# Second attention: turned maxima and outputs move from the query scores' ring and VectorE to the key scores' ring and ScalarE

**Profiler page.** The page is one execution under the profiler, slowest core; times in us unless marked ns, Lnnn a source line. Parts: engine busy times, 40 slices in busy tenths (PEclk is TensorE's granted clock), DMA queues, the critical chain, the costliest instruction groups (busy, mean ns, idle before and its releaser), DMA issues. The chain is left out here.

```text
span 3125.9 us, 65727 instructions
## 1 busy us (share of the span) xinstructions
PE 2827.6 (90%) x26519; PEld 1517.1 (49%) x26520; DVE 2630.9 (84%) x3704; ACT 1919.0 (61%) x3446; POOL 663.6 (21%) x1035
## 2 busy tenths in 40 slices
PE   4888899882799999999999999999989999999987
PEld 3555555551243334333334333333356666666655
DVE  4888888876999999999999999999757787778667
ACT  2555555541388888888888888888844343433335
POOL 1343333342232222100000000000023333333300
PEclk9999999995699999999999999999999999999999
DMA  2233333326221323221122222110322221243247
GB/s 72 64 93 93 91 95 95 89 68 139 52 36 24 56 56 54 56 54 22 39 56 56 54 56 54 18 43 22 100 66 75 79 78 50 79 145 97 98 133 258
DMA packets 254883, 231.71 MB, mean 74 GB/s; under 512 B 62189, under 2 KB 237293, under 8 KB 254317
## 3 DMA queue, kind: packets, MB, share of 16 engines
q1 hardware_dynamic: 238200, 193.91, 24.5%
q0 software_dynamic: 16384, 33.64, 3.5%
HBM read 125.78 MB, written 101.07 MB: 73 GB/s over the span
## 5 line engine op out<-in xcount | busy, mean ns | idle before, releaser
L1812 ACT ACTIVATE at_ex<-at_so 128x512 f32<-128x512 f32 (+1 forms) x2304 | 1181.5, 576 | 331.0 <-PE at_so L1645 160.7
L1850 DVE TENSOR_REDUCE at_best<-at_p 128x2 f32<-128x1024 f32 (+3 forms) x1280 | 1280.9, 1058 | 95.5 <-PE at_p L1665 67.9
L1684 PE MATMUL at_so<-at_qs,at_ks 50*128 50x512 f16 (+3 forms) x2560 | 721.5, 351 | 11.7 <-ACT at_ex L1812 6.6
L1665 PE MATMUL at_p<-at_ks,at_qs 48*128 48x512 f16 (+3 forms) x2560 | 673.4, 357 | 57.0 <-DVE at_best L1850 54.6
L1755 PE MATMUL at_so<-at_ex,at_vs 128*32 128x256 f32 (+2 forms) x8704 | 695.8, 392 | 0.0
L2069 ACT ACTIVATE e_hh<-e_hb,e_b1act,e_shrink 128x512 f16<-128x512 f32 x256 | 199.1, 778 | 390.1 <-PE e_hb L2006 390.1
L1684 PEld LDWEIGHTS at_so<-at_qs,at_ks 50*128 50x128 f16 x2560 | 186.0, 93 | 469.1 <-ACT at_ex L1812 407.7
L1318 POOL DMA_INDIRECT e_xg<-s_xn,e_token x128 | 123.3, 964 | 1228.8 <-DVE e_token L1313 1049.4
L2035 PE MATMUL e_ob<-e_w2h,e_hh 128*128 128x256 f16 x1024 | 279.5, 273 | 12.4 <-DVE e_hl L2144 12.3
L1755 PEld LDWEIGHTS at_so<-at_ex,at_vs 128*32 128x32 f32 x8704 | 171.7, 108 | 226.4 <-issue 113.6
L2037 PE MATMUL e_ob<-e_w2h,e_hl 128*128 128x256 f16 x1024 | 279.2, 273 | 0.0
(11 more groups left out here) (280 smaller groups left out, 4236.4 us busy)
## 6 DMA issues: line engine op xcount, KB each, us to landing
s_v<-a_v SPq DMA_DIRECT2D x64, 256.0 KB, 3.0
s_qk<-a_part SPq DMA_DIRECT2D x128, 128.0 KB, 2.4
at_vs<-s_v SPq DMA_DIRECT2D x32, 512.0 KB, 10.6
s_eo<-at_empty SPq DMA_DIRECT2D x16, 1024.0 KB, 7.6
e_w<-w SPq DMA_DIRECT2D x16, 1024.0 KB, 8.9
f_rows<-s_eo SPq DMA_DIRECT2D x32, 512.0 KB, 7.2
at_qs<-s_qk SPq DMA_DIRECT2D x96, 128.0 KB, 4.4
at_ks<-s_qk SPq DMA_DIRECT2D x96, 128.0 KB, 7.2
```

Of the source, the lines that this page charges most:

```text
L1665: last = pe.matmul(out, qs[rows, buf, p, qt * P:(qt + 1) * P], ks[rows, buf, p, ch * SEG:ch * SEG + w], start=True, stop=ch != qc)
L1684: last = pe.matmul(so[:, v % NST, at:at + w], ks[rows, r, p, kt * P:(kt + 1) * P], qs[rows, r, p, q0:q0 + w], start=True, stop=not diag)
L1812: ev.done(act.activation(ex[:, v % NE, 0:width], so[:, v % NST, 0:width], ACT.Exp, scale=exp_scale), "ex")
L1850: last = dve.tensor_reduce(best[:, row:row + PAIRS * TT + 1:PAIRS * TT, ch], p1[:, at % NP1, :, to:to + w], AX, ALU.max)
```

**Old kernel.**

| what | value |
|---|---|
| time, median of 3 runs | 3129.96 us (3125.85 to 3130.57) |
| profiled execution, its own time | 3127.68 us |
| span of the profile | 3125.9 us |
| TensorE busy over the span | 2827.6 us (90%) |
| VectorE busy | 2630.9 us (84%) |
| ScalarE busy | 1919.0 us (61%) |
| GpSimd busy | 663.6 us (21%) |

**Computes.**

```python
def _L1_attn_ref(x, wq, bq, wk, bk, wv, bv, wo, bo):
    ...
    q, k = _apply_rope(q, k, sin, cos)
    att = jnp.einsum('bhtd,bhsd->bhts', q, k) * scale
    att = jnp.where(causal[None, None], att, -jnp.inf)
    att = jax.nn.softmax(att, axis=-1)
    y = jnp.einsum('bhts,bhsd->bhtd', att, v)
    y = y.transpose(0, 2, 1, 3).reshape(B, T, C)
    return jnp.einsum('btc,dc->btd', y, wo) + bo
# feed-forward: top 2 of 8 experts for each token, w1 256x1024, relu, w2 1024x256, biases, gates
```

**Patch.** Turned maxima and outputs take their places in the ring of the key scores, in the order in which TensorE makes them. ScalarE empties them: the maxima by two copies (float32 and float16), the outputs by one copy into `turned`. GpSimd subtracts to get the maxima's low part, and divides the outputs; VectorE keeps the reciprocal. The maxima are turned two half steps after the last query scores of their quarter, not behind the second chunk of the next one. `mT` has two buffers. GpSimd's scatters of the routing table, a loop of 64 at the stage's start before, are set one behind each division and behind one of the low parts of a group. Besides, the experts read their bias without a copy, some semaphores of the experts' sizes are merged, and the final stage's loads are counted for two segments together.

```diff
-        mT = sb("mT", [QROWS, PART, P], F16)
+        mT = sb("mT", [QROWS, 2, PART, P], F16)
+        mfull = sb("mfull", [QROWS, 2, P])
+        turned = sb("turned", [P, 2, SEG])
...
+        TURNED = 4
+        turnings = {}
+        for qc in range(SPB):
+            h = 2 * (ends[qc] + 1) + TURNED
+            turnings.setdefault(h % (2 * NS), []).append(("o", h // (2 * NS), qc))
+        turnings.setdefault(2, []).append(("t", 0, 2))
+        for ahead, qc in ((0, 3), (1, 0), (1, 1)):
+            closed = max(u for u, x in zip(slot_of, run) if x[1:3] == (ahead, qc))
+            turnings.setdefault(closed + 2, []).append(("t", ahead, qc))
+
+        def turned_before(g, u):
+
+            return [(kind, g + by, qc) if kind == "t" else (kind, g - by, qc) for kind, by, qc in turnings.get(u, [])
+                    if (g + by < NGROUPS if kind == "t" else g >= by)]
+
+        turn_after = [len(quarter(0, 0)) + 1, len(quarter(0, 0)) + len(quarter(0, 1)) + 1]
+        ring = {("t", 0, 0): 0, ("t", 0, 1): 1}
+        for g in range(NGROUPS):
+            for u in range(2 * NS):
+                for x in turned_before(g, u) + [("k", g, 2 * u), ("k", g, 2 * u + 1)]:
+                    ring[x] = len(ring)
+        ring["o", NGROUPS - 1, SPB - 1] = len(ring)
...
+        def wait_free(e, x):
+            if ring[x] >= NST:
+                e.wait_ge(ex_taken, ring[x] + 1 - NST)
...
+                def low_part(g, qc):
+                    ev.wait(pool, "mfull", g, qc + 1)
+                    pool.wait_ge(ex_taken, ring["t", g, qc] + 1)
+                    ev.done(pool.tensor_tensor(mT[:, qc % 2, 1], mfull[:, qc % 2], mT[:, qc % 2, 0], ALU.subtract), "mlow")
+
+                def divide(g, qc):
+                    ev.wait(pool, f"y_out{qc % 2}", g, qc // 2)
+                    ev.wait(pool, "rden", g, qc + 1)
+                    sums = turned[:, qc % 2].rearrange("p (t h w) -> p t h w", t=TT, w=HW)
+                    out = yout[:, qc % 2].rearrange("p t (h d) -> p t h d", d=HD)
+                    ev.done(pool.tensor_tensor(out, sums[:, :, :, 0:HD], rden[:, qc % 2].unsqueeze(3).to_broadcast([P, TT, G, HD]),
+                                               ALU.mult), "divided")
+
+                low_part(0, 0)
+                low_part(0, 1)
+                scattering = 0
+                for g in range(NGROUPS):
+                    for u in range(2 * NS):
+                        for kind, of, qc in turned_before(g, u):
+                            (low_part if kind == "t" else divide)(of, qc)
+                            if (kind == "o" or qc == 1) and scattering < NT:
+                                scatter(scattering)
+                                scattering += 1
                 pool.wait_ge(scattered, 16 * TOPK * NT)
...
+                    at_ring = ring["k", g, v]
+                    if i == 0:
+                        wait_free(pe, ("k", g, v))
...
-                def turn_maxima(g, it, n, items, k):
-                    _, ahead, qc = items[k]
-                    at = n + k
-                    if at >= NP1:
-                        ev.wait(pe, "mx", it, at + 1 - NP1)
-                    ev.wait(pe, "neg", g + ahead, qc + 1)
-                    pe.transpose(p1[:, at % NP1, 0, 0:P], negmax[:], ident[:]).then_inc(ev.sem["s1"], 2)
-
-
-                def turn_outputs(g, n, items, k):
-                    _, back, qc = items[k] if k < len(items) else ("o", 0, SPB - 1)
-                    at = n + k
-                    ev.wait(pe, "mx", g, at + 1 - NP1)
-                    if back > g:
-                        last = pe.transpose(p1[:, at % NP1, 0, 0:P], ident[:], ident[:])
-                    else:
-                        ev.wait(pe, "oc", g - back, qc + 1)
-                        for t in range(TT):
-                            cols = slice(t * P, (t + 1) * P)
-                            last = pe.transpose(p1[:, at % NP1, 0, cols], osb[:, qc % 2, cols], ident[:])
-                    last.then_inc(ev.sem["s1"], 2)
+                                last.then_inc(filled, 1)
+
+                def turn_maxima(g, qc):
+                    x = "t", g, qc
+                    ev.wait(pe, "neg", g, qc + 1)
+                    wait_free(pe, x)
+                    pe.transpose(so[:, ring[x] % NST, 0:P], negmax[:], ident[:]).then_inc(st, 1)
+
+
+                def turn_outputs(g, qc):
+                    x = "o", g, qc
+                    ev.wait(pe, "oc", g, qc + 1)
+                    wait_free(pe, x)
+                    for t in range(TT):
+                        cols = slice(t * P, (t + 1) * P)
+                        last = pe.transpose(so[:, ring[x] % NST, cols], osb[:, qc % 2, cols], ident[:])
+                    last.then_inc(st, 1)
...
-                    while due_now and items[due_now[0]][0] != "c":
-                        rows_alone(g, r, use, g, LEAD, items, due_now[0])
-                        due_now = due_now[1:]
+                    for kind, of, qc in turned_before(g, 2 * s + p):
+                        (turn_maxima if kind == "t" else turn_outputs)(of, qc)
...
+                def take_maxima(g, qc):
+                    x = "t", g, qc
+                    src = so[0:QROWS, ring[x] % NST, 0:P]
+                    act.wait_ge(st, ring[x] + 1)
+                    if g > 0 or qc >= 2:
+                        ev.wait(act, f"m_in{qc % 2}", g, G * PART * (qc // 2))
+                    ev.done(act.activation(mfull[:, qc % 2], src, ACT.Copy, scale=1.0 / LIFT), "mfull")
+                    act.activation(mT[:, qc % 2, 0], src, ACT.Copy, scale=1.0 / LIFT).then_inc(ex_taken, 1)
+
+                def take_outputs(g, qc):
+                    x = "o", g, qc
+                    act.wait_ge(st, ring[x] + 1)
+                    if g > 0 or qc >= 2:
+                        ev.wait(act, "divided", g, qc - 1)
+                    act.activation(turned[:, qc % 2], so[:, ring[x] % NST], ACT.Copy).then_inc(ex_taken, 1)
...
+                            if h % PAIRS == 0:
+                                for kind, of, qc in turned_before(g, 2 * s + h // PAIRS):
+                                    (take_maxima if kind == "t" else take_outputs)(of, qc)
+                            if h == 0 and (not first or s >= NE // G):
+                                ev.wait(act, "pv", g, s - NE // G + 1)
                             v = G * s + h
-                            ev.wait(act, "st", g, v + 1)
-                            ev.done(act.activation(ex[:, v % NE, 0:width], so[:, v % NST, 0:width], ACT.Exp, scale=exp_scale), "ex")
+                            at_ring = ring["k", g, v]
+                            act.wait_ge(st, at_ring + 1)
+                            act.activation(ex[:, v % NE, 0:width], so[:, at_ring % NST, 0:width], ACT.Exp,
+                                           scale=exp_scale).then_inc(ex_taken, 1)
...
-                def normalise(g, outputs, back, qc):
-                    if back > g:
-                        dve.memset(rden[:, qc % 2, 0, 0:1], 1.0).then_inc(ev.sem["mx"], 1)
-                        return
-                    turned = outputs.rearrange("p (t h w) -> p t h w", t=TT, w=HW)
-                    ev.wait(dve, f"y_out{qc % 2}", g - back, qc // 2)
-                    ev.done(dve.reciprocal(rden[:, qc % 2], turned[:, :, :, HD]), "rden")
-                    ev.wait(dve, "rden", g - back, qc + 1)
-                    out = yout[:, qc % 2].rearrange("p t (h d) -> p t h d", d=HD)
-                    dve.tensor_tensor(out, turned[:, :, :, 0:HD], rden[:, qc % 2].unsqueeze(3).to_broadcast([P, TT, G, HD]),
-                                      ALU.mult).then_inc(ev.sem["mx"], 1)
+                def denominators(g, qc):
+                    sums = turned[:, qc % 2].rearrange("p (t h w) -> p t h w", t=TT, w=HW)
+                    dve.wait_ge(ex_taken, ring["o", g, qc] + 1)
+                    ev.done(dve.reciprocal(rden[:, qc % 2], sums[:, :, :, HD]), "rden")
...
-                    elif item[0] == "o":
-                        normalise(g, p1[:, at % NP1, 0, :], item[1], item[2])
-                    else:
-                        _, ahead, qc = item
-                        src = p1[0:QROWS, at % NP1, 0, 0:P]
-                        ev.wait(dve, "m_in", g + ahead, G * PART * qc)
-                        ev.done(dve.tensor_scalar(mT[:, 0], src, 1.0 / LIFT, None, ALU.mult), "mstep")
-                        ev.wait(dve, "mstep", g + ahead, qc + 1)
-                        dve.scalar_tensor_tensor(out=mT[:, 1], in0=src, scalar=1.0 / LIFT, in1=mT[:, 0],
-                                                 op0=ALU.mult, op1=ALU.subtract).then_inc(ev.sem["mx"], 1)
...
+                        before = ("t", g + ahead, qc - 1) if qc else ("t", g + ahead - 1, SPB - 1)
+                        if before in ring:
+                            dve.wait_ge(st, ring[before] + 1)
...
-                    for s in range(NS):
```

(111 more changed lines are left out.)

48 lines of the change are left out of this document (12 added, 36 removed).

**Outcome.** Run time went down by 1.4%.

The changed kernel takes 3084.32 us (median; 3081.55 to 3088.96) against 3129.51 us before (the table's 3129.96 is the median of the first three of these four runs): 45.2 us less, ratio 0.9859 (95% interval 0.9842 to 0.9876). The forecast was a gain of 16 us; the change gave nearly three times that.

What follows compares the result with a forecast made beforehand. TensorE, VectorE and ScalarE were taken to run in step, with TensorE's 57 us of idle time the most to win; 38 us won less 22 given back, about 16 off 3130, gave 3114 us, range 3078 to 3144.

Steps and rivals of the forecast that it cites:

- ScalarE's copies: Second attention, ScalarE per quarter: one output copy 0.617 us, two 64x128 copies about 0.3 us each; 1.2 us, 77 in all.
- VectorE's lighter load: Second attention, per quarter: two maxima operations and the division leave VectorE, 0.98 us, or 63 us over 64 quarters.
- The freed places: Turned blocks leave the two-buffer ring of query scores, where the maxima's transpose makes TensorE stand still 14.3 us in 44 times.
- dropping the experts' bias copies: In the experts, the bias copies dropped by the change were counted as nothing.
- the spread scatters: Scatters spread over GpSimd's idle time were counted as nothing.
- 38 us won: Second attention: two thirds of TensorE's idle time expected to go with the emptied ring and the lighter VectorE, 38 us.
- 22 given back: Second attention: ScalarE's late buffers expected to give back some 22 us, 64 x 0.35 us.
- 57 us in 64 quarters: Second attention: all idle time of TensorE in 64 quarters, 57 us, taken as the most that can be won.
- the maxima have only just been asked for: Second attention: the reason given why TensorE stands still at the transpose of the maxima, 14.3 us in 44 times.

**Why the gain was nearly three times the forecast.**

**The main cause.** The change pays mainly because the turned blocks no longer take places in the two-buffer ring of query scores. Put back as empty places into the changed kernel, 8 in each of 16 head groups, they cost 45.7 us (3130.03 against 3084.32 us), as much as the change had gained. That kernel keeps ScalarE's copies, VectorE's lighter load and the new order of the transposes, so none of these makes the gain without the free places. The small work of the empty places alone, one matrix column and one cell each, cost 10.6 us (3094.94 us), so the places themselves cost about 35 us. The division is rough, since each of these times is known to about 5 us.

**How a place costs.** TensorE takes its instructions in order. At one turning in the kernel before, the maxima were ready at 1507.00 us and the transpose began at 1507.69, released by the reduction of VectorE that freed the place. The next key scores stood behind it. Over all 64 turnings TensorE stood still for 22.6 us ahead of the transposes of maxima; in the changed kernel it is 0.5 us. In the kernel with empty places, weight loads and products of the query scores waited 46.4 us until VectorE had freed those places.

**Where the forecast was right.** The direction, the stage and the sizes of the moved operations held: ScalarE's three copies measure 1.14 us a quarter against 1.2 expected. The freed places, which the forecast named as one source of the gain, are the main one. The gain that the profiles show is inside the second attention (the span from first to last exponential fell by 38.4 us of the 38.7 us by which the profiled spans differ); dropping the experts' bias copies was rightly counted as nothing that shows. What the spread scatters did inside the stage was not tested.

**The step that failed: the sum, 38 us won and 22 given back.** The forecast won 38 us by the freed places and VectorE's lighter load together, and gave 22 us back for ScalarE's copies and the buffers that they hold. The 22 us are 0.35 us a quarter, a figure that no row or run shows. The places alone are worth about 35 us, nearly all of the 38. The rest (the copies and their buffers, the new order of the transposes, VectorE's relief) should then have cost 19 us, and it won about 10: the changed kernel with empty places, once its 10.6 us of small work are taken off, stands at 3119.4 us, about 10 below the kernel before, though it carries every copy and all of the places. How those 10 us divide was not separated. Either the copies cost less than 22 us, or what else changed won more than the forecast allowed. Making all copies twice cost 31.4 us for another 73 us of work (3115.76 us); that is the price of copies when ScalarE is already fuller, and not that of the first ones. In the trace ScalarE's busy time in the stage rose by only 36 us (1206.9 to 1242.6), although the rows of the copies add to 73: its operations overlap more.

**The bound in the sum.** The 38 us were two thirds of TensorE's idle time, 57 us in 64 quarters, which the forecast took as the most that could be won. Idle time is not such a bound here. From the first exponential to the end of the last transposes TensorE's idle time fell from 58.9 to 34.8 us, 24 us, some 20 of them at the transposes of maxima; another 14 us came out of its busy time, 1403.2 before and 1389.5 after, in which the same products ran closer together (the ends of matmuls in a trace are modelled, so the border between busy and idle is not sharp):

```profile
821.90:2284.00 1462.10, 1403.19 (x18039) 569.83 (x18035) 1325.66 (x1581) 1206.92 (x2368) 136.66 (x240) 1.00 0.24 49
```

```profile
821.30:2245.50 1424.20, 1389.45 (x18037) 581.14 (x18035) 1271.09 (x1393) 1242.58 (x2555) 216.46 (x389) 1.00 0.26 50
```

(the stage before and after: stretch, length, then busy us and instructions of TensorE, its weight loads, VectorE, ScalarE and GpSimd, granted clock, DMA share, GB/s.) The granted clock is full in both (1.00). The Trainium skill, "Trainium Kernel Development and Optimization", section Best Practices, says that the distance to the roofline is not to be judged by the busy share of matmuls; this trace agrees, with 14 us less busy time for the same products.

**The reason that was not borne out: VectorE's lighter load.** The forecast credited part of the gain to 63 us less work for VectorE. In the kernel before, leaving out 33 us of that work with the places kept changed nothing (3129.99 against 3129.97 us): VectorE's idle time grew by as much as its work shrank. The other half of that work was not tested. What counts is where the work stands: 58 us of dead work outside the places cost 33.0 us in the changed kernel (3117.29 us) and 34.7 us on top of the empty places (3164.76 against 3130.03 us). So VectorE's work is not free everywhere, but the half that was tested cost nothing in the places where it stood.

**A reason read wrongly.** The forecast said that TensorE stands still at the transposes because the maxima have only just been asked for. In the trace of the kernel before, 48 of the 64 transposes began 0.10 us after a reduction of VectorE had ended, when the maxima had been there for 0.70 us or more. They waited for the place, not for the maxima.

**What to carry to other kernels.**

Small blocks that borrow a place in a short ring can cost more than their own work: here about 35 us for 128 almost empty places, or 0.27 us each. Price them by what stands behind them in the producer's order. Less work for a nearly full engine gains nothing where that engine would only wait instead; the same engine's work in another place can have a price, so test the work where it stands. And do not take an engine's idle time as the most that can be won: its busy time can shrink too, as TensorE's did here by 14 us.

**What the runs showed of the hardware.**

VectorE was the busiest engine beside TensorE in the kernel before, 92.6% from 1000 to 2000 us, and yet 33 us less of its work, taken out where the turned blocks were emptied, left the time at 3130.0 us. The Trainium skill, "Perfetto Trace Analysis", section Identifying Performance Opportunities, says that the engine with the highest occupancy is the most contended one and to be optimized first, with TensorE judged by other measures; that pick would have been VectorE here, and the run with less work does not bear it out for the work that it left out. Work of VectorE elsewhere in the stage did have a price, 33 us for 58. Besides, ScalarE's copies of 73 us by their rows added 36 us to its busy time in the stage.
